# Weights by casting transfers, and the low-rank part summed inside each ffn product, in a chunked linear-attention layer

### What is the reference?

```python
xn = layernorm(x)                                  # x: 8 x 2048 x 1024, f32
q, k, v = silu(xn @ Wq), silu(xn @ Wk), silu(xn @ Wv)   # 1024 x 1024 each; 16 heads of 64
# lightning attention, chunks of 128 rows, per head; kv is 64 x 64
o  = ((q_i @ k_i.T) * mask) @ v_i + lam_q * (q_i @ kv)
kv = lam_c * kv + (k_i * lam_k).T @ v_i
o  = layernorm(o) * gamma + beta
s  = (o * sigmoid(xn @ Wg1 @ Wg2)) @ Wo
low = up_aux @ (lora_up @ (lora_down @ down_aux))  # (1024x50)(50x4)(4x100)(100x1024)
g  = silu(xn @ W.T + b + xn @ low.T)
out = x + s * g
```

### What does the change do?

Every weight is loaded by a transfer that GpSimd issues and that casts f32 to bf16 on its way into the weight's tile, at most six at a time; the ring (now six slots) is left to x and the residual. The casts on GpSimd, the 16 products and the adds on VectorE are gone. The low-rank part is instead a factor pair: `lora_down @ down_aux` is put beside Wg1, so that `t1` also gives four columns per row (twice over), `lu` gives `up_aux @ lora_up`, and each pair of `F` sums begins with four products over 32 rows each, in two row groups. K of block 1 is streamed between wv's pieces, Q of block 2 stands behind the first attention, and F of block 0 goes into block 1, F of block 6 into block 7. The transposed x has three buffers and G two. At the end the last transposed o is copied in two halves, the last product goes over k outside, and VectorE does the last two adds.

```diff
-NRING = 8
+NRING = 6
@@ make_steps
-    for w, b in ((WK, 0), (WK, 1), (WV, 0)):
-        s += [("st", w, k, b) for k in range(8)]
-    s += [("small",), ("lp", 0), ("lp", 1), ("t1", 0), ("qh", 0), ("kvd", 0), ("s", 0, 0),
...
+    s = [("ld", WQ, 0), ("ld", WQ, 1), ("xst", 0), ("ld", WQ, 2), ("xst", 1), ("xn", 0), ("xt", 0),
+         ("ld", WQ, 3), ("xn", 1), ("xt", 1)]
...
+    s += [("ld", w, k) for w in (WK, WV) for k in range(8)] + [("small",)]
+    s += [("ld", WF, k) for k in range(2)]
...
+    s += [("st", WK, k, 0) for k in range(8)]
+    for u in range(4):
+        s += [("K", 1, u), ("st", WV, 2 * u, 0), ("st", WV, 2 * u + 1, 0)]
+    s += [("qh", 0), ("kvd", 0), ("qh", 1)] + [("ld", WF, k) for k in range(2, 4)]
...
+    s += [("ld", WO, k) for k in range(8)]
+    s += [("Q", 2, 0), ("lp",), ("Q", 2, 1), ("lu", 0), ("lu", 1), ("t1", 0), ("Q", 2, 2), ("gd", 0, 0),
+          ("no", 1), ("t1", 1), ("Q", 2, 3), ("gd", 0, 1), ("y", 0)]
+    s += block_steps(1, four("F", 0) + four("F", 1) + four("O", 0) + four("K", 2) + four("V", 2))
@@ sp_program
+                if e[1] in (2, 3, 4):
+                    sp.wait_ge(s_w[{2: (WQ, 0), 3: (WQ, 2), 4: (WV, 3)}[e[1]]], 16)
@@ pool_program
-        def cast(w, k):
-            pool.wait_ge(*loaded(("w", w, k)))
-            pool.tensor_copy(out=WS[w][:, k * 1024:(k + 1) * 1024],
-                             in_=slot(("w", w, k))[:]).then_inc(s_cast, 1)
+            if kind == "ld":
+                w, k = st[1], st[2]
+                n = WLOADS.index((w, k))
+                if n == 0:
+                    pool.wait_ge(*loaded(("x", 0)))
+                if n >= 6:
+                    pool.wait_ge(s_w[WLOADS[n - 6]], 16)
+                pool.dma_start(out=WS[w][:, k * 1024:(k + 1) * 1024],
+                               in_=dws[w][k * 128:(k + 1) * 128, :]).then_inc(s_w[(w, k)], 16)
@@ dve_program
-            elif kind == "wf":
-                k, h = st[1], st[2]
-                dve.wait_ge(*loaded(("w", WF, k)))
-                dve.wait_ge(*summed(st))
-                dve.tensor_tensor(out=WS[WF][:, k * 1024 + h * 512:k * 1024 + (h + 1) * 512],
-                                  in0=slot(("w", WF, k))[:, h * 512:(h + 1) * 512],
-                                  in1=bank(st)[:], op=ALU.add).then_inc(s_ud, 1)
@@ act_program
             elif kind == "t1":
+                b = st[1]
                 act.wait_ge(*summed(st))
-                act.activation(out=T1[:], in_=bank(st)[:, 0:256],
-                               func=AF.Copy).then_inc(s_ua, 1)
+                act.activation(out=D4[b % 2][64:128, :], in_=bank(st)[64:128, 0:256], func=AF.Copy)
+                for r in range(2):
+                    ins = act.activation(out=T1[b % 2][64 * r:64 * r + 64, :],
+                                         in_=bank(st)[0:64, 0:256], func=AF.Copy)
+                ins.then_inc(s_ua, 1)
@@ pe_program
+        def low_rank(b, u, bank0, bank1):
+
+            for j in range(2):
+                for r, out in ((0, bank0), (1, bank1)):
+                    oc = 2 * (u + r) + j
+                    pe.matmul(out[:, j * 256:(j + 1) * 256],
+                              U4[64 + 32 * r:96 + 32 * r, oc * 128:(oc + 1) * 128],
+                              D4[b % 2][64 + 32 * r:96 + 32 * r, :],
+                              start=(j == 0), stop=False, tile_position=(64 + 32 * r, 0))
...
-                pe.matmul(bank(st)[:], LMB[:, k * 128:(k + 1) * 128],
-                          UAUXB[:, h * 512:(h + 1) * 512],
-                          start=True, stop=True).then_inc(s_u, 1)
```

More of the change, by code:

```diff
@@ L81, in block_steps @@
     g, h, t = 2 * b, 2 * b + 1, 2 * b + 4
-    at = {i: [] for i in range(-1, 20)}
+    n = len(fill)
+    at = {i: [] for i in range(-1, n)}
     after_o = max(fill.index(("O", b - 1, 3)), 7)
-    after_f = fill.index(("F", b, 3))
-    at[-1] += [("t1", b), ("s", g, 0)]
+    after_f = fill.index(("F", b, 3)) if ("F", b, 3) in fill else 0
+    at[-1] += ([("t1", b)] if b >= 2 else []) + [("s", g, 0)]
     at[0] += [("s", g, 1), ("kt", g)]
@@ L96, in block_steps @@
         at[2] += [("y", 1)]
-    at[4] += [("qh", h)]
+        at[4] += [("xst", 6), ("xst", 7)]
+        at[5] += [("xn", 6), ("xn", 7)]
     at[5] += [("no", g)]
@@ L101, in block_steps @@
     at[after_o + 2] += [("qkv", h), ("sv", h), ("kvm", h), ("ost", h), ("kvd", h + 1)]
+    last = min(max(after_o + 5, 13), n - 3)
     if t < NTILE:
-        at[5] += [("xst", t)]
-        at[6] += [("xn", t), ("xst", t + 1)]
-        at[8] += [("xn", t + 1)]
         at[max(after_f + 1, 9)] += [("xt", t)]
         at[max(after_f + 2, 12)] += [("xt", t + 1)]
[L108 to L111, removed]
+    at[last] += [("no", h)]
+    if t + 2 < NTILE:
+        at[last] += [("xst", t + 2), ("xst", t + 3)]
+        at[last + 1] += [("xn", t + 2), ("xn", t + 3)]
+    at[last + 1] += [("nt", h), ("qh", g + 2), ("qh", h + 2)]
+    at[min(last + 3, n - 1)] += [("y", h)]
     s = list(at[-1])
@@ L146, in make_steps @@
-    for b in range(2, NB - 1):
+    s = [("ld", WQ, 0), ("ld", WQ, 1), ("xst", 0), ("ld", WQ, 2), ("xst", 1), ("xn", 0), ("xt", 0),
+         ("ld", WQ, 3), ("xn", 1), ("xt", 1)]
+    s += [("st", WQ, 0, 0), ("st", WQ, 1, 0), ("xst", 2), ("ld", WQ, 4), ("xn", 2),
+          ("st", WQ, 2, 0), ("xst", 3), ("ld", WQ, 5), ("xt", 2), ("st", WQ, 3, 0), ("xn", 3),
+          ("st", WQ, 4, 0), ("xt", 3), ("ld", WQ, 6), ("ld", WQ, 7)]
+    s += [("ld", w, k) for w in (WK, WV) for k in range(8)] + [("small",)]
@@ new lines, in make_steps @@
+    s += [("s", 0, 0), ("V", 1, 0), ("s", 0, 1), ("kt", 0), ("V", 1, 1), ("qkv", 0),
+          ("sv", 0), ("kvm", 0), ("ost", 0), ("kvd", 1)] + [("ld", WF, k) for k in range(4, 8)]
+    s += [("V", 1, 2), ("s", 1, 0), ("xst", 4), ("xst", 5), ("V", 1, 3), ("s", 1, 1), ("kt", 1),
+          ("no", 0), ("xn", 4), ("xn", 5), ("nt", 0), ("xt", 4), ("qkv", 1), ("sv", 1), ("kvm", 1),
+          ("ost", 1), ("kvd", 2), ("qh", 2), ("qh", 3), ("xt", 5)]
+    s += [("ld", WO, k) for k in range(8)]
+    s += [("Q", 2, 0), ("lp",), ("Q", 2, 1), ("lu", 0), ("lu", 1), ("t1", 0), ("Q", 2, 2), ("gd", 0, 0),
+          ("no", 1), ("t1", 1), ("Q", 2, 3), ("gd", 0, 1), ("y", 0)]
@@ L147, in make_steps @@
+    s += block_steps(1, four("F", 0) + four("F", 1) + four("O", 0) + four("K", 2) + four("V", 2))
+    for b in range(2, NB - 2):
         s += block_steps(b, four("O", b - 1) + four("F", b) + four("Q", b + 1) + four("K", b + 1)
                          + four("V", b + 1))
+    b = NB - 2
+    s += block_steps(b, four("O", b - 1) + four("Q", b + 1) + four("K", b + 1) + four("V", b + 1))
     b = NB - 1
     g, h = 2 * b, 2 * b + 1
[L152 to L156, removed]
+    s += [("t1", b), ("s", g, 0), ("F", b - 1, 0), ("s", g, 1), ("kt", g), ("F", b - 1, 1),
+          ("gd", b, 0), ("qkv", g), ("sv", g), ("kvm", g), ("ost", g), ("F", b - 1, 2), ("gd", b, 1),
+          ("s", h, 0), ("F", b - 1, 3), ("s", h, 1), ("O", b - 1, 0), ("no", g), ("O", b - 1, 1),
+          ("qkv", h), ("sv", h), ("ost", h), ("O", b - 1, 2), ("nt", g), ("O", b - 1, 3), ("F", b, 0),
+          ("y", g), ("no", h), ("F", b, 1), ("F", b, 2), ("nt", h), ("F", b, 3), ("y", h),
+          ("OL", 0, 0), ("OL", 0, 1), ("OL", 1, 0), ("OL", 1, 1)]
@@ L198, in build @@
     XN = [mk(f"XN{i}", [128, 1024], BF16) for i in range(2)]
-    XNT = [mk(f"XNT{i}", [128, 2048], BF16) for i in range(2)]
+    XNT = [mk(f"XNT{i}", [128, 2048], BF16) for i in range(3)]
     QT = [mk(f"QT{i}", [128, 2048], BF16) for i in range(2)]
@@ L202, in build @@
     VO = [mk(f"VO{i}", [128, 2048], BF16) for i in range(2)]
-    G = mk("G", [128, 2048], BF16)
+    G = [mk(f"G{i}", [128, 2048], BF16) for i in range(2)]
     TH = mk("TH", [128, 2048], F32)
@@ L218, in build @@
     IDB = mk("IDB", [128, 128], BF16)
-    T1 = mk("T1", [128, 256], BF16)
+    WARM = mk("WARM", [128, 1], BF16)
+    T1 = [mk(f"T1{i}", [128, 256], BF16) for i in range(2)]
+    D4 = [mk(f"D4{i}", [128, 256], BF16) for i in range(2)]
+    U4 = mk("U4", [128, 1024], BF16)
     COLS = mk("COLS", [128, 24], F32)
@@ L260, in build @@
     s_c = sem("small_loaded")
+    s_cols = sem("cols_loaded")
+    s_zero = sem("factors_zeroed")
     s_m = sem("mask_loaded")
@@ L273, in build @@
     s_xte = sem("xnt_stored")
-    s_cast = sem("w_cast")
-    s_sm = sem("small_cast")
+    s_w = {(w, k): sem(f"w{w}_{k}_loaded") for w in range(5) for k in range(8)}
     s_kv0 = sem("kv_zeroed")
@@ L294, in build @@
     s_res = sem("residual_added")
+    s_fin = sem("last_residual_added")
     STEPS = make_steps()
[L299 to L302, removed]
+    LOADS = [("x", t) for t in range(6)]
     for b in range(NB):
@@ L323, in build @@
     OTHER = {"xt": s_xte, "kt": s_ktm, "nt": s_un, "kvm": s_kv}
+    STREAM = {}
+    for st in STEPS:
+        if st[0] == "st" and st[2] == 7:
+            STREAM[st] = [("st", "QKV"[st[1]], st[3], u) for u in range(4)]
     SUM, EMPTIED = {}, {}
```

(173 more changed lines are left out.)

72 lines of the change are left out of this document (25 added, 47 removed), and 6 rows, old and new, of the table s.

### What did one profiled run look like?

How to read it: one execution, slowest core, us unless ns; L and a number is a source line. 1 busy time by engine, 2 the same in 40 slices (tenths; PEclk the granted TensorE clock), 3 DMA queues, 4 the chain that set the end, 5 groups by cost and what they waited for, 6 DMA issues and landing times.

```text
span 417.8 us, 10444 instructions; the slowest of 8 cores (411.5 to 417.8 us)
## 1 busy us (share of the span) xinstructions
PE 368.0 (88%) x3900; PEld 283.8 (68%) x3900; DVE 167.2 (40%) x239; ACT 182.1 (44%) x365; POOL 162.3 (39%) x188
## 2 busy tenths in 40 slices
PE   0399957867999999899998999899989999999874
PEld 0278823336778768785887768785878578867764
DVE  3600002597246436531646144702744153514631
ACT  0313322423562472656164724564274715463360
POOL 1666635416655305440352117140554035211633
PEclk9999996977999999999999999999999999999998
DMA  7999997256851621610143003310230001000202
GB/s 189 322 318 327 317 321 243 102 155 202 251 204 53 170 83 54 202 53 0 52 136 121 0 2 142 115 51 2 76 126 3 0 33 72 3 0 2 102 25 80
DMA packets 15985, 49.18 MB, mean 118 GB/s; under 512 B 1962, under 2 KB 4138, under 8 KB 15936
## 3 DMA queue, kind: packets, MB, share of 16 engines
q1 hardware_dynamic: 15936, 48.51, 35.7%
HBM read 40.11 MB, written 8.39 MB: 116 GB/s over the span
## 4 chain that ended last, share of the span: by engine, by line
PE 59%; DMA 11%; DVE 10%; issue 8%; POOL 5%; ACT 5%; SPq 1%; DVEq 1%; ACTq 0%; POOLq 0%
PE pr L718 32%; PE pr L728 11%; PE pr L609 4%; DMA LDL<-ldownt 4%; DMA RING<-wk 3%; PE po L785 2%; DMA RING<-x 2%; PE pr L740 2%; PE ps L757 2%; POOL QH L862 2%; ACT ON L589 2%; DMA RING<-wq 2%; DVE BSX L423 2%; PE pr L682 1%; DVE SAB L473 1%
## 5 line engine op out<-in xcount | busy, mean ns | idle before, releaser
L881 POOL TENSOR_TENSOR RING<-RING,SG 128x512 f32<-128x512 f32 x28 | 35.8, 1280 | 105.6 <-DVE SG L508 103.3
L718 PE MATMUL pr<-XNT,WF 128*128 128x256 bf16 x512 | 59.3, 277 | 2.7 <-DVE WF L463 2.7
L473 DVE TENSOR_TENSOR SAB<-ps,MASKT 128x1024 bf16<-128x1024 f32 x32 | 39.1, 1223 | 55.8 <-PE ps L757 55.6
L718 PEld LDWEIGHTS pr<-XNT,WF 128*128 128x128 bf16 x512 | 50.1, 99 | 10.7 <-issue 4.2
L718 PE MATMUL pr<-YT,WO 128*128 128x256 bf16 x448 | 53.2, 273 | 0.3 <-DVE YT L496 0.3
L600 ACT ACTIVATE UN<-pr,HALF 128x128 bf16<-128x128 bf16 x128 | 46.4, 474 | 12.6 <-PE pr L609 12.6
L728 PE MATMUL pr<-WV,XNT 128*128 128x512 bf16 x224 | 50.6, 381 | 0.2 <-ACT TH L555 0.2
L718 PEld LDWEIGHTS pr<-YT,WO 128*128 128x128 bf16 x448 | 42.1, 98 | 7.2 <-issue 1.7
L496 DVE SCALAR_TENSOR_TENSOR YT<-TH,UN 128x1024 bf16<-128x1024 f32 x16 | 19.5, 1221 | 67.4 <-ACT UN L600 67.4
L718 PE MATMUL pr<-XNT,WQ 128*128 128x256 bf16 x384 | 45.1, 273 | 0.8 <-ACT XNT L527 0.8
L718 PE MATMUL pr<-XNT,WK 128*128 128x256 bf16 x384 | 44.5, 273 | 0.0
(11 more groups left out here) (92 smaller groups left out, 497.1 us busy)
## 6 DMA issues: line engine op xcount, KB each, us to landing
RING<-x SPq DMA_DIRECT2D x16, 512.0 KB, 6.9
RING<-xt SPq DMA_DIRECT2D x16, 512.0 KB, 4.4
y<-RING SPq DMA_DIRECT2D x14, 512.0 KB, 3.1
RING<-wq SPq DMA_DIRECT2D x8, 512.0 KB, 12.5
RING<-wk SPq DMA_DIRECT2D x8, 512.0 KB, 11.3
RING<-wv SPq DMA_DIRECT2D x8, 512.0 KB, 11.8
RING<-wt SPq DMA_DIRECT2D x8, 512.0 KB, 15.7
RING<-wo SPq DMA_DIRECT2D x8, 512.0 KB, 4.5
```

Source lines behind the costliest of these rows:

```text
L473: dve.tensor_tensor(out=SAB[:, w * 1024:(w + 1) * 1024], in0=PS[:], in1=MASKT[:, w * 1024:(w + 1) * 1024], op=ALU.mult).then_inc(s_mk, 1)
L718: mm = pe.matmul(bank(st)[:, j * 256:(j + 1) * 256], WS[w][:, k * 1024 + oc * 128:k * 1024 + (oc + 1) * 128], src[:, k * 256:(k + 1) * 256 ...
L881: pool.tensor_tensor(out=acc, in0=acc, in1=SG[n % 2][:], op=ALU.add).then_inc(s_res, 1)
```

### How fast was the old version?

| | before |
|---|---|
| median of 3 runs | 418.69 us (417.6 to 421.42) |
| the profiled execution | 419.44 us, span 417.8 us on its slowest core |
| TensorE matmul busy | 368.0 us, 88% |
| ScalarE, VectorE, GpSimd busy | 182.1, 167.2, 162.3 us |
| HBM read, written | 40.11 MB, 8.39 MB |

### Did it help?

Change in run time: +0.96%.

The changed kernel took 422.37 us (median of 13 runs, 420.06 to 423.2 without one disturbed run), the kernel before 417.6 us (median of 13, the three of the table above among them). The ratio is 1.0096, 95% interval 1.007 to 1.0122: slower by 1%, where 399 us had been forecast.

What follows compares the result with a forecast made beforehand. TensorE was taken to bound the kernel from about 107 to 395 us. Gains of 5 + 12.7 + 6 + 2 + 1.5 = 27 us, less 7 us given back, left 399 us, 8 times in 10 between 388 and 413 us.

Steps and rivals of the forecast that it cites:

- 3.5 us for 64 products: Low-rank products: 64 products of 256 columns, in two row groups beside each other, estimated at 3.5 us.
- 2 us saved: Low-rank part: 16 products of 5.4 us become 64 products estimated at 3.5 us, so 2 us saved.
- The first weight matmul: Front: the first weight matmul was expected some 5 us earlier, with two x tiles going first.
- matmuls and transfers stay nearly paired, at 325 GB/s: Front: 14 MB for Q, K and V take about 43 us, their matmuls about as long, so nearly paired.
- in order between its own work: GpSimd issues the transfers in order between its own work; one reason for the estimated 7 us given back.
- 7 us given back: Estimated loss against the gains, for W landing late, GpSimd's order of issue and two more ScalarE copies.
- 12.7 us of TensorE's idle time: 60 to 100 us: all this idle time goes, 6.9 us of it one wait for the small casts.
- 6 us of lowered clock: 60 to 100 us: TensorE's granted clock of 0.83 and 0.74 costs about 6 us more, which goes too.
- The tail: End of kernel: halving the last transposes' wait and moving the last adds to VectorE gives 1 to 2 us.
- The named way to a slower time: Casting transfers at half the plain rate: 14 MB land near 85 us, kernel about 432 us; slower by over 1%: 0.08.
- W landing late: Block 0's F: 20 MB of weights take over 60 us, so W may land late; within the 7 us.
- the two more copies on ScalarE: t1 costs ScalarE two more copies; one reason for the estimated 7 us given back.

### Why was the prediction wrong?

**The main cause: the low-rank part in each F sum.** The prediction priced it at 3.5 us for 64 products, 0.22 us for each four; as the 16 products it replaces were busy 5.4 us, it booked 2 us saved, and it put the wait for a second PSUM bank at nothing. With the products and their waits left out of the F sums (the products on W), the changed kernel took 406.45 us instead of 422.37, 15.6 us less by the ratios to the kernel before (0.9723 against 1.0096). Two things make that up. The products themselves hold TensorE 0.75 us in the block that was compared, so some 6 us in eight. And a pair of F sums can't begin before two PSUM banks are free. Before, the second bank had until the second sum to come free; now TensorE stands 11.5 us in all at these products, for VectorE's `SG` (the product s * g), ScalarE's `TH` (the gate's tanh) and others that empty banks. Part of that comes back elsewhere when the products go: of the 15.8 us between the profiled executions 7.3 were busy and 8.5 idle time. The diff showed that wait, `bank_free` of the next unit ahead of `low_rank`, and the sum left it out. When each sum waited only for its own bank, the idle time fell to 1.5 us, but the products, no longer side by side, were busy 12.4 us instead of 6.3, and the kernel took 417.64 us, 4.4 us less. The Trainium skill (TensorEngine Tiling (Array Packing), Gotcha 1: PSUM Pressure) says that different row tiles write to different PSUM banks and can't use one bank at the same time; that is the form of this code, and 10 of the 11.5 us went when the two row tiles were no longer paired.

**The second cause: the front does not stay paired.** The first weight matmul did come earlier, at 15.2 instead of 18.9 us, 3.7 us where 5 had been forecast. But the step "matmuls and transfers stay nearly paired, at 325 GB/s" failed: the matmuls that take the weights as they land ended at 69.5 instead of 58.1 us. The third x tile (128 rows) is loaded only behind the first piece of wq, GpSimd stands 9.27 us for its statistics, and the weight pieces behind it in GpSimd's order aren't issued; the DMA share was 0.67 from 20 to 40 us against 0.99 before, and TensorE, idle in that stretch for 7.2 us, had a granted clock of 0.74 instead of 1.00, so part of it was spent at 1.2 GHz. With the third and fourth x tile loaded at once the kernel took 416.01 us, 6.8 us less. With wq's pieces issued ahead but the tile still late it took 420.57 us; wk's pieces then stood behind the same wait, and TensorE waited 5.15 us for the tile, so how much each of the two costs is not shown. The Trainium skill (DMA: Bandwidth & Descriptors, Anatomy of one DMA, and SWDGE vs HWDGE vs iDMA) says that casting transfers are issued by GpSimd only, which no run here tries, and that a DMA's semaphore wait is held on the issuing sequencer. On the wait the trace agrees: GpSimd itself stood 5.66 us ahead of the first piece, until an x tile had landed. The 9.27 us are a wait of its arithmetic that stood ahead of the pieces in its list. The prediction named the issue "in order between its own work" as one of three reasons for 7 us given back, and still let the front gain 5 us.

**The idle time from 60 to 100 us.** All 12.7 us of TensorE's idle time there and 6 us of lowered clock were booked as gain. The wait of 6.9 us for the small casts is gone, as forecast, but 7.3 us of the 40 are still idle and the clock was still 0.74 from 80 to 100 us. What the lost wait gave was used up by the later end of the matmuls at the front: the first chunk's attention began at 75.0 us, against 73.9 before. A gain in a stretch counts from the moment at which the stretch can begin.

**The tail and the steady blocks.** 1 to 2 us had been forecast for the tail, and from the 13th of the 16 chunks of attention to the end the kernel gained 4.0 us, with F of block 6 moved into block 7. A gain that the prediction did not see is that TensorE's waits for VectorE's masked scores, 7.5 us in six of them before, shrank to 0.7 us in one. Without the low-rank products a steady block took 44.1 us against 45.6 before; that the shorter wait is the reason was read from the traces and not tried alone.

**The named way to a slower time was not the one.** Casting transfers at half the rate were feared. 11.06 MB written, so 22.1 MB of f32 read, took 17.5% of 16 engines' 421.4 us, which is 73.7 us or 300 GB/s; the plain ones of before moved 48.51 MB in 35.7% of 417.8 us, 325 GB/s, and those of the changed kernel 26.39 MB in 19.8%, 316 GB/s. So the casting transfers ran 5 to 8% slower, not at half the rate.

**What is left of the gap.** With both causes taken out together the kernel took 400.74 us (0.9558), close to the forecast 399 us, but that is partly luck. The forecast had given back 7 us, and it held 3.5 us for products that this kernel leaves out. Without these two it would stand at some 388 us, a gain of 31 us, and the measured gain is 18 us. So the gains had been booked too high as well. Two of them can be named: the matmuls on streamed weights still ended at 59.5 to 63.3 us, later than the 55.8 to 58.4 us of before and not 5 us earlier, and 9.1 us of the 40 from 60 to 100 us were still idle. Of the reasons for the 7 us, W landing late appears in none of TensorE's waits, and the two more copies on ScalarE were not tried alone.

### What carries over to other kernels?

When work is folded into every repetition to save a one-off stage, price its waits with its instructions: which buffers must now be free at once, and what else was to empty them. Transfers moved to an engine that also computes stand, as here, behind the waits of its own work. Walk that engine's list up to the first wait for data which is itself still in a queue.

### What did the runs show of the hardware that was not expected?

- Four products of 32 rows by 256 columns in two row groups and two banks hold TensorE 0.33 us from their start to the next product (216.69 to 217.01, 220.61 to 220.94 us). Two in one row group hold it as long (209.97 to 210.29 us, where each sum makes its own part), so halving the products of a call saved nothing.
- A delay of some 3.6 us at the front grew on the way: the cores that stood 9.3 to 10.0 us at the third x tile ended 8 to 11 us behind those that stood 5.9 and 6.4 us. Cores 0 and 5, 3.6 us apart at the tile, were 6.8 us apart at the end of the streamed matmuls (63.1 and 69.9 us) and 9.5 at the end. Their mean granted clock was 0.992 and 0.976; from 20 to 40 us it was 0.91 and 0.74.
